# Score distances of the first pass taken from operand rows, and a new place for the emptying of score units, in a fused transformer block

## What was changed

- A first-pass unit now multiplies 62 rows in place of 48, and gets the same four small `blocks` matmuls as a second-pass unit, with a fourth constant table of `blocks` (the distances the other way around). `dist` and its making at the start are gone.
- DVE empties such a unit with one `tensor_reduce` over both heads, 2 x 333 columns.
- In `ORDER`, the numbers now stand for PE alone. `empty0`, `empty1` and `empty2` are the places at which DVE or ACT empties the units.
- Nearly all the places of the other names are new, and the two banks are shared out anew (`BANK_OF`).
- On SP the rows of `mt1` are now issued ahead of the images, and those of `mt2` behind `h_old`. On POOL `sum_edges` stands ahead of the second `low_part`.

```diff
 ORDER = {
-    0: [0, "pv3", "xt0", 1, 2, "y2", "mt1"],
+    0: [0, 1, "empty0", 2, "empty1", "empty2", "xt0", "pv3"],
...
-    8: [0, "*edges", 1, 2, "pv1", "ffn0", "mt3"],
+    8: [0, 1, 2, "empty0", "*edges", "x2t1", "empty2", "empty1", "pv1", "*high1", "ffn0", "ffn1", "*proj1", "mt3"],
...
+EMPTY = {"empty0": 0, "empty1": 1, "empty2": 2}
...
                 if has("own", it):
-                    load_max("mt2", 2, it)
                     wait_alone(sp, h_bias_ready, it + 1)
                     if has("prev", it):
                         step_taken(sp, "proj1", it)
                     sp.dma_start(h_old[:, :, :], h_bias[:, :, :]).then_inc(h_old_loaded, 16)
+                    load_max("mt2", 2, it)
...
                 wait_alone(dve, scored[k], slot_uses_max(n, p, second) + 1)
-                for i in range(2):
-                    at = 2 * i + p % 2
-                    last = dve.tensor_tensor_reduce(slot[k][0:rows(t), i, 0:S], slot[k][0:rows(t), i, 0:S],
-                                                    dist[0:rows(t), (2 - t) * P:(2 - t) * P + S], 1.0, -3.0e38, ALU.add,
-                                                    ALU.max, row_max[0:rows(t), (p // 2) % 2, t, at:at + 1])
-                last.then_inc(emptied[k], 1)
+                dve.tensor_reduce(row_max[0:rows(t), (p // 2) % 2, t, p % 2:4:2], slot[k][0:rows(t), :, 0:S], AX.X,
+                                  ALU.max).then_inc(emptied[k], 1)
...
                     if what == "max":
-                        at = slice(HALF * a, HALF * a + KPROD)
+                        at = slice(HALF * a, HALF * a + KLIN)
                         lhs, rhs = q_aug[at, q, here], k_aug[at, q, :]
...
-                    last = pe.matmul(slot[k][0:rows(t), a, 0:S], lhs, rhs, start=True, stop=(what == "max"))
-                for n in range(2 if what == "exp" else 0):
+                    last = pe.matmul(slot[k][0:rows(t), a, 0:S], lhs, rhs, start=True, stop=False)
+                for n in range(2):
                     first, end = t * P + HALF * n, min(t * P + HALF * (n + 1), S)
                     for a in range(2):
                         at = slice(HALF * a, HALF * a + HALF)
                         last = pe.matmul(slot[k][0:rows(t), a, first:end], blocks[at, n, 0:rows(t)],
-                                         blocks[at, 2, 0:end - first], start=False, stop=(n == 1))
+                                         blocks[at, 2 if what == "exp" else 3, 0:end - first], start=False, stop=(n == 1))
```

More of the change, by code:

```diff
@@ L10 @@
 F32R = mybir.dt.float32r
-I32 = mybir.dt.int32
 U16 = mybir.dt.uint16
@@ L34 @@
 SE = S + 1
-BW = S + 2 * P
 HALF = P // 2
@@ L85 @@
 BANK_OF = {name: k for k, names in enumerate((
-    "xt0 otok3 mt1 ont1 proj0 qk2 mt2 otok0 x2t0 ffn1 pv1 mt3 otok1 v2 ffn5 ffn7 pv2 otok2 y0 low_bv low45 w1t0 w1t1 w1t3 w2t1 w2t2".split(),
-    "pv3 y2 xt1 qk0 qk1 proj1 pv0 qk3 v01 x2t1 ffn0 ffn2 ffn3 ffn4 ffn6 ont0 mt0 y1 low01 low23 low67 w1t2 scale2 w2t0 w2t3".split(),
+    "xt0 otok3 mt1 ont1 qk1 proj0 qk2 mt2 qk3 x2t0 ffn1 pv1 otok1 v2 ffn5 ffn7 ont0 mt0 otok2 low_bv low01 low45 low67 w1t1 w1t3".split(),
+    "pv3 y2 xt1 qk0 proj1 pv0 otok0 v01 x2t1 ffn0 ffn2 mt3 ffn3 ffn4 ffn6 pv2 y0 y1 low23 w1t0 w1t2 scale2 w2t0 w2t1 w2t2 w2t3".split(),
 )) for name in names}
@@ L218, in early_fusion_kernel @@
         ident_half = sb("ident_half", [P, P], F16)
-        blocks = sb("blocks", [P, 3, P], F16)
-        dist = sb("dist", [P, BW])
+        blocks = sb("blocks", [P, 4, P], F16)
         mhalf = sb("mhalf", [P, NT])
@@ L275, in early_fusion_kernel @@
         wo_raw = flat[:, NC * 3 * D:NC * 4 * D].rearrange("p (c n) -> p c n", c=NC)
-        old_flat = h_old[:, :, :].rearrange("p t d -> p (t d)")
-        steps_i = old_flat[:, 0:BW].bitcast(I32)
-        steps_f = o_norm[:, :, :].rearrange("p t d -> p (t d)")[:, 0:BW]
         relu_flat = relu_T[:, :, :].rearrange("p a b -> p (a b)")
@@ L446, in body @@
                 nxt = it + 1
+                if has("own", it):
+                    load_max("mt1", 1, it)
                 if has("load", it):
@@ L450, in body @@
                 if has("own", it):
-                    load_max("mt1", 1, it)
                     step_taken(sp, "v2", it, back=1)
@@ L504, in _ @@
         def _(pool):
-            pool.iota(steps_i, pattern=[[1, BW]], base=-2 * P, channel_multiplier=-1).then_inc(pool_step, 1)
             pool.memset(mhalf[:, :], -0.5)
             pool.memset(ident[:, :], 0.0).then_inc(pool_step, 1)
-            pool.wait_ge(pool_step, 2)
+            pool.wait_ge(pool_step, 1)
             pool.affine_select(out=ident[:, :], in_=ident[:, :], compare_op=ALU.not_equal, fill=1.0,
@@ L569, in body @@
                     make_rstd(1, it - 1)
+                if has("load", it):
+                    sum_edges(it + 2)
                 if has("next", it):
@@ L578, in body @@
                 if has("load", it):
-                    sum_edges(it + 2)
                     image_tokens(it + 2)
@@ L695, in body @@
                     for name in ORDER[s]:
-                        if name in (0, 1, 2):
-                            what, t, k = UNITS[second][name]
+                        if name in EMPTY:
+                            what, t, k = UNITS[second][EMPTY[name]]
                             if what == "exp" and (got := exp_of(it, p)):
@@ L745, in tables @@
                 dve.memset(v_next[:, :, :, HD + 1:32], 0.0)
-                dve.wait_ge(pool_step, 1)
-                step(dve.tensor_copy(steps_f, steps_i))
-                step(dve.tensor_scalar(dist[:, :], steps_f, -1.0, None, ALU.mult))
-                step(dve.tensor_tensor(dist[:, :], steps_f, dist[:, :], ALU.min))
-                dve.tensor_scalar(dist[:, :], dist[:, :], UNIT, None, ALU.mult)
                 dve.wait_ge(consts_ready, 1)
@@ L1017, in scores @@
                 g, first = q // 2, q % 2 == 0 and t == 0
-                if first and what == "exp" and isinstance(it, int) and it == 0:
+                if first and what == "max" and isinstance(it, int) and it == -1:
                     pe.wait_ge(rows_loaded, 16 * 6)
@@ L1228 @@
     blocks_in = np.stack([ROOT_UNIT * (query == key), ROOT_UNIT * (query == key + HALF),
-                          2 * ROOT_UNIT * np.minimum(np.minimum(query, HALF - 1) - key, 0)], 1).astype(np.float16)
+                          2 * ROOT_UNIT * np.minimum(np.minimum(query, HALF - 1) - key, 0),
+                          2 * ROOT_UNIT * np.minimum(key - np.minimum(query, HALF - 1), 0)], 1).astype(np.float16)
     blocks_in = np.concatenate([blocks_in, blocks_in])
```

## The program it belongs to

```python
h = concat([clip(sum(abs(conv(x))), 0, 1), txt])          # (32, 333, 256)
scores = q @ k.T / sqrt(16) - slopes[head] * abs(pos_k - pos_q)
h = h + (softmax(scores) @ v) @ W_out.T + b_out           # q, k, v of layernorm(h)
r = maximum(bitlinear(n, w_fc) + gate * (n @ v.T @ fast_b.T @ u.T), 0)   # n = layernorm(h)
h = h + bitlinear(r * r, w_proj)
```

## The kernel as it stood

| | |
|---|---|
| three runs | 1699.01, 1701.06, 1703.38 us (median 1701.06) |
| the profiled execution | 1702.71 us, of which its span 1700.9 us |
| PE busy | 90% of the span |
| DVE busy | 79% |
| ACT busy | 65% |
| POOL busy | 39% |
| mean granted clock of PE | 0.979 |

### Profiler output for the unedited kernel

One profiled execution on the slowest core, in us unless ns is written; L12 is line 12 of the kernel. 1 busy time (PEld: TensorE's weight loads), 2 busy tenths in 40 slices (PEclk: granted clock), 3 DMA queues, 4 the chain that ended last, 5 costly groups with the idle time before them and its releaser, 6 DMA issues.

```text
span 1700.9 us, 53262 instructions
## 1 busy us (share of the span) xinstructions
PE 1536.6 (90%) x15622; PEld 973.9 (57%) x15622; DVE 1350.4 (79%) x4841; ACT 1106.1 (65%) x2666; POOL 655.4 (39%) x521
## 2 busy tenths in 40 slices
PE   4779999999999999999999999999999999999985
PEld 2345556666555666655666655565655556566554
DVE  5878888888888888888888888888888888888742
ACT  2456766667676666767666676766667676666652
POOL 4114434344443434444333434433343443333212
PEclk9779999999999999999999999999999999999997
DMA  4111222221122212112221211222121122221100
GB/s 127 55 44 54 72 71 70 65 66 48 58 71 70 70 60 70 46 60 71 70 70 60 70 46 60 71 69 70 61 69 47 59 71 69 70 61 57 46 26 16
DMA packets 120028, 105.79 MB, mean 62 GB/s; under 512 B 30004, under 2 KB 111076, under 8 KB 119992
## 3 DMA queue, kind: packets, MB, share of 16 engines
q1 hardware_dynamic: 119992, 105.33, 20.1%
HBM read 23.14 MB, written 10.91 MB: 20 GB/s over the span
## 4 chain that ended last, share of the span: by engine, by line
PE 48%; DVE 16%; issue 14%; SPq 7%; ACT 6%; POOL 4%; DMA 3%; DVEq 1%; ACTq 0%; POOLq 0%
PE bank L1086 25%; PE bank L1059 9%; PE slot L1035 8%; SPq L435 5%; DVE slot L832 5%; POOL act_T_low L526 3%; DMA q_aug<-max_rows 3%; ACT relu_T L683 3%; DVE row_max L832 2%; PE bank L1078 2%; DVE act_T_high L969 2%; PE bank L1096 1%; PE slot L1040 1%; SPq L442 1%; DVE o_norm L881 1%
## 5 line engine op out<-in xcount | busy, mean ns | idle before, releaser
L832 DVE CUSTOM_DVE_ANT_0 slot<-slot,dist 128x333 f32<-128x333 f32 (+1 forms) x1536 | 738.3, 528 | 114.0 <-PE slot L1035 97.0
L645 ACT ACTIVATE probsT<-slot 128x333 f32<-128x333 f32 (+1 forms) x1536 | 574.9, 442 | 170.0 <-PE slot L1040 169.4
L526 POOL TENSOR_TENSOR act_T_low<-relu_T,act_T_high 128x666 fp32r<-128x666 f32 x128 | 205.3, 1604 | 211.6 <-ACT relu_T L683 174.6
L1035 PE MATMUL slot<-q_aug,k_aug 62*128 62x333 f16 (+1 forms) x1536 | 244.8, 315 | 32.0 <-DMA q_aug<-max_rows 25.2
L1035 PE MATMUL slot<-k_aug,q_aug 48*128 48x333 f16 (+1 forms) x1536 | 242.9, 312 | 6.5 <-DVE row_max L832 2.5
L1059 PE MATMUL bank<-probsT,v_sb 128*32 128x333 f32 (+1 forms) x3072 | 247.3, 454 | 1.4 <-DMA v_sb<-v_next 0.5
L1086 PE MATMUL bank<-w2T,act_T_high 128*128 128x256 f32 (+1 forms) x768 | 195.3, 293 | 21.8 <-POOL act_T_low L526 20.5
L832 DVE DVE_READ_ACCUMULATOR2_ANT row_max<- 128x1 f32 (+1 forms) x1536 | 214.0, 139 | 0.0
L1040 PEld LDWEIGHTS slot<-blocks 64*128 64x128 f16 (+1 forms) x3072 | 164.2, 102 | 40.0
L1086 PE MATMUL bank<-w2T,act_T_low 128*128 128x256 f32 (+1 forms) x768 | 186.4, 282 | 0.0
L1086 PE MATMUL bank<-x2T_high,w1T_high 128*128 128x333 f16 x512 | 159.3, 311 | 28.6 <-DVE relu_T L933 26.4
(11 more groups left out here) (133 smaller groups left out, 2878.0 us busy)
## 6 DMA issues: line engine op xcount, KB each, us to landing
v_sb<-v_next SPq DMA_DIRECT2D x32, 768.0 KB, 3.7
q_aug<-qk_parts SPq DMA_DIRECT2D x768, 20.8 KB, 1.9
k_aug<-qk_parts SPq DMA_DIRECT2D x768, 20.8 KB, 1.9
h_old<-h_bias SPq DMA_DIRECT2D x32, 384.0 KB, 2.6
imgA<-x_dram SPq DMA_DIRECT2D x32, 256.0 KB, 2.7
out_dram<-x SPq DMA_DIRECT2D x32, 256.0 KB
imgB<-x_dram SPq DMA_DIRECT2D x32, 128.0 KB, 2.5
q_aug<-max_rows SPq DMA_DIRECT2D x256, 2.6 KB
```

The costliest lines, as they stand in the source:

```text
L526: pool.tensor_tensor(act_T[1][:, m:m + 2, :], relu_T[:, m:m + 2, :], act_T[0][:, m:m + 2, :].bitcast(F32), ALU.subtract).then_inc(squares_ ...
L645: last = act.activation(probsT[0:rows(t), h % RING, t, :], slot[k][0:rows(t), i, 0:S], ACT.Exp, scale=slope(h) / UNIT)
L832: last = dve.tensor_tensor_reduce(slot[k][0:rows(t), i, 0:S], slot[k][0:rows(t), i, 0:S], dist[0:rows(t), (2 - t) * P:(2 - t) * P + S], 1. ...
L1035: last = pe.matmul(slot[k][0:rows(t), a, 0:S], lhs, rhs, start=True, stop=(what == "max"))
```

## Timing with the edit

New time over old: 0.9648, so faster.

The changed kernel takes 1641.04 us (median of 4 runs, 1637.97 to 1645.15), the kernel before 1701.23 us beside it; the ratio is 0.9648, 95% interval 0.9623 to 0.9673. The profiled span is 1639.8 us, against 1700.9. Of these 61 us, 42.9 come from the 27 turns between the first `y0` and the 28th, 11.5 from the head before them (the first `y0` starts at 147.50 us, before at 158.96) and 6.6 from the tail. A turn, as a mean of 22 from one start of `y0` to the next, went from 49.71 to 48.04 us.

What follows compares the result with a forecast made beforehand. PE was taken to set the turn, six waits costing 3.5 us of it. Per turn +1.45 (matmuls) - 0.7 (order) - 2.2 (waits) = -1.45 us, times 31 turns 45 us: 1656 us, forecast 1625 to 1695, wider range 1612 to 1728.

Steps and rivals of the forecast that it cites:

- What bounds: Loop turn: PE sets its 49.81 us, with 46.68 us of work; six waits cost 3.5 us; DVE is not the bound.
- counts in full: First-pass `blocks` matmuls: their 1.45 us per turn lie on PE, which sets the turn, so all of it lengthens the turn.
- The `blocks` matmuls: First-pass units on PE: four added matmuls cost 0.06 us per unit, 24 units, 1.45 us per turn.
- the open point: Runs on PE: the rows read contained no three units in a row that all have six weight loads.
- the rival of the weight loads: Runs of units on PE: weight loads pace them, 5.3 us more per turn, 1820 us; chance 0.04.
- PE's own work: PE per turn: 46.3 us, plus 1.45 for added matmuls, minus 0.7 for fewer changes between units and banks: 47.05 us.
- DVE's maximum: First-pass emptying on DVE: 0.85 us, 0.76 start to start; 2 to 4 us less DVE work per turn, saving nothing itself.
- The waits: PE's waits per turn: about 1.3 of 3.5 us left, some removed, some staying, some new; -2.2 us.
- step 8's wait: PE ahead of step 8's first second-pass unit, for group 2's rows: 0.89 us before, 0.2 to 0.4 expected to stay.
- The sum: Whole turn: +1.45 - 0.7 - 2.2 = -1.45 us; over 31 turns 45 us, giving 1656 us.
- The rival of waits in other places: PE at the three slots: waits stay elsewhere, only added PE work remains, 23 us slower, 1724 us; chance 0.18.
- The forecast case: Whole kernel's time: the main forecast, 1625 to 1695 us, given a chance of 0.60.

Runs made afterwards that it cites:

- e7: Changed kernel with one maximum per head, two of 333 columns per first-pass unit in place of one of 666: 1642.71 us.
- e1: Kernel before with the new scores and single maximum alone, its order, banks, SP and POOL kept: 1698.12 us.
- e3: Changed kernel without the four `blocks` matmuls of each first-pass unit: 1629.45 us.
- e2: Changed kernel with the old scores, so the new order and banks alone: 1636.14 us.
- e9: e2 with the rows of group 2 issued ahead of `h_old` on SP: 1622.07 us.
- e4: Changed kernel with the rows of group 2 issued ahead of `h_old` on SP again, as before the change: 1622.55 us.
- e12: e4 with the two stores of the output issued by ACT in step 4 in place of SP: 1619.39 us.
- e8: Changed kernel with every emptying, DVE's and ACT's, put back directly behind its unit: 1726.63 us.
- e11: Changed kernel with only the units that ACT empties emptied directly behind their unit; DVE keeps the new places: 1728.76 us.

## Looking back

### Why the prediction was right or wrong

- **What bounds.** Held for the waits, but not for the step that PE's added work "counts in full". The gain lies in PE's waits, and DVE is not the bound: in e7 more work of DVE changed the time by 0.1%. But PE does not set the whole turn. e1 gives PE 0.92 us more (and DVE 3.7 us less) and the turn stays the same; e3 takes 1.0 us from it and the usual turn loses 0.48. In the changed kernel SP's queue sets the time from step 15's last unit to the rows of step 8, and PE the rest.
- **The `blocks` matmuls** were put at 0.06 us per unit, 1.45 us per turn. (The 14 more operand rows are 12, as above; no term of the sum used them.) Start to start a unit in a run takes the 0.21 us that were forecast; what they add to PE is 0.04 us, 1.0 us per turn, by e3, since a unit without them gives way to its successor later. A run of units that all have six loads, the open point, keeps its 0.21 us, and the rival of the weight loads falls. The Trainium skill, "TensorE: Matmul & The Clock Gate", section Back-to-back issue gap, puts a pair of weight load and matmul of 128 columns at about 81 ns, an estimate of 0.32 us for four; the 0.06 us that the timeline shows for four of 64 columns, two at a time, do not follow it.
- **PE's own work** was forecast to grow from 46.3 to 47.05 us. Without the waits the turn is 48.04 - 1.53 - 0.3 (0.1 for the tail at each of three waits) = 46.2: it did not grow. The recorded work of one turn tells where the miss of 0.85 us lies: the new scores add 0.92 us to the old order (46.68 to 47.60, e1) and 0.60 to the new one (45.66, e2, to 46.26), where 1.45 were forecast; the new order takes 1.02 us from the old scores (46.68 to 45.66) and 1.34 from the new ones (47.60 to 46.26), where 0.7 were. Both terms were mis-sized, to the same side.
- **DVE's maximum** at 0.85 us, 0.76 start to start: measured 0.844 and 793.39 to 794.15, 0.76. DVE's work in a turn fell by 4.5 us (41.21 to 36.75), forecast 2 to 4. That this saves nothing by itself held (e1, e9 against e4, e7).
- **The waits.** Those of 0.85, 0.21, 0.21 us went, as forecast. `y0` has 0.16 left, forecast 0.2 to 0.4. The slots of `empty0` and `mt1`, put at 0.4 us, cost nothing in the changed kernel.
- **A step that failed** is step 8's wait, and with it the sentence that SP's moved steps "cost no more". Forecast 0.2 to 0.4 us, measured 1.17: `h_old` ahead of the rows was seen, with 0.54 us, but the chain was taken to start at the `CAST`. It starts in SP's queue, which is still at the stores, 0.87 us later than before against the `CAST`. e4 took 0.77 us of it away by one line (18.5 us of time), e12 the rest.
- **The sum** of -1.45 us per turn came out at -1.67, from two errors of opposite sign: the waits fell by some 1.7 us (3.5 to 1.53 + 0.3) where 2.2 were forecast, and PE's own work stayed where +0.75 was. Outside the 27 turns 18.1 us were gained, where four turns' worth, 5.8 us, stood in the forecast: the head with its clock was not looked at. That the time lies so well inside the range is in part luck: the terms were off to both sides.
- **The rival of waits in other places** (1724 us) did not come about, but its mechanism exists: in e8 and e11 DVE, late behind instructions that overlap with POOL's, holds PE at a slot for 1.8 us, and the times are 1727 and 1729. The forecast case's own bounds of 1625 to 1695 hold the 1641, and the new order, not the new scores, is why. PE's idle time, said to come near 1 us per turn, was 48.05 - 46.26 = 1.79.

### What to carry to other kernels

Where the busiest engine's waits have many causes, the order of the engines that empty its buffers can be worth more than their work: here places in ACT's order, at equal work, were worth 5% of the time. Work taken from the busiest engine, or given to it, counts only where no other chain runs beside it: of 1.0 us here half reached the turn. For a wait at the end of a chain of DMAs, look at what the issuing queue is doing when the data is ready, before looking at the data: moving one issue behind two others was worth 18 us. And after an order has been moved, look for short instructions that have become long in the timeline, and for the other engine that ran there.

### What was not expected of the hardware

A DVE instruction of 0.17 us took 1.06 when it began 0.07 us after one of POOL, and 0.17 when 0.05 us before: whole turns of 47.1 or 48.1 us hang on which of the two is first. Splitting an image's transfer into 112 and 15 rows, which looks like waste, saves 198 us against one DMA of 127 rows (1839 to 1641). And a PE wait of 1.86 us could cost 1.26 us more by a lower clock behind it.
